# Routing in single steps inside the first attention, keys in the combining stage, values from 128-row tiles

### What does this kernel compute?

```python
x = x + tanh(g_xattn[0]) * cross_attention0(layernorm(x), ctx)   # 8 heads of 128, every query against all 616 keys
x = x + tanh(g_ffn[0])   * routed_experts0(layernorm(x))         # 8 experts, top 2, capacity 320 slots each
x = x + tanh(g_xattn[1]) * cross_attention1(layernorm(x), ctx)   # 16 heads of 64, a batch's queries against its 77 keys
x = x + tanh(g_ffn[1])   * dense_experts1(layernorm(x))          # 8 experts, all tokens, mixed by two softmaxes
...
# routed_experts0: place of a token in its expert, in order of tokens
logits = clip(xf @ Wr); top_v, top_i = top_k(logits, 2)
oh = experts[:, None] == arange(E)
pos = sum(cumsum(oh, axis=0) * oh, axis=-1) - 1
kept = pos < cap
xe[experts, pos] = xf[tokens]            # scatter of rows; those with pos >= cap are dropped
```

### Which lines change?

The routing of the first three pairs of token tiles is cut into single steps, and each step is placed at one unit of the attention's later turns; the fourth pair's routing stays in the dispatch. The attention's loop is unrolled, and GpSimd no longer copies queries. The top two experts are found by the engine's own top-eight and index instructions. The sixteen key jobs move from the dispatch to the combining stage. Values are made from ten jobs of up to 128 context rows (five tiles, two halves) in place of sixteen of 77 rows; four of the ten are made in the dispatch and stored at the start of the first experts, six stay in the combining stage. Some of the second attention's buffers now share memory with the folded weights.

```diff
+def route_address(eng, own, g, p):
+    ...
+    own(eng.tensor_scalar(r.base[:, :, at], by_k, float(CAP), None, ALU.mult))
+    own.need()
+    own(eng.tensor_tensor(r.where_to[:, :, at], r.pos[:, :, at], r.base[:, :, at], ALU.add))
+    own.need()
+    own(eng.tensor_tensor(r.where_to[:, :, at], r.where_to[:, :, at], r.over[:, :, at], ALU.add))
+    own.need()
+    eng.tensor_copy(r.scatter_at[:, :, at], r.where_to[:, :, at]).then_inc(r.at_done, 1)
+def route_scatter(pool, g, t, k):
+    pool.wait_ge(r.at_done, t // PAIR + 1)
+    pool.indirect_dma_start(out=g.expert_in, ..., in_=r.xn[:, t, :], ...).then_inc(r.scattered, 16)
...
 attention0:
+    def steps(engine_step):
+        for n in range(TURNS * UNITS + DRAIN):
+            engine_step(n // UNITS, n % UNITS)
+    def routed(turn):
+        return turn - 1 if 0 < turn < TURNS else None
+    def late(turn):
+        return turn - 2 if turn > 1 else None
 pool, step(turn, s), behind the unit's normalisation:
+    if p is not None:                       # p = routed(turn)
+        if s == 10: route_power(pool, g, p)
+        if s in (11, 12): route_normalise(pool, g, p * PAIR + s - 11)
+    if p is not None and turn < TURNS:      # p = late(turn)
+        if s == 3: route_expert(pool, g, p)
+        if s == 6: route_counted(pool, g, p)
+        if s == 7: route_seen(pool, own, g, p)
+        if s == 13: route_address(pool, own, g, p)
+        if s in (14, 15): route_scatter(pool, g, p * PAIR, s - 14)
+        if s in (1, 2) and p > 0: route_scatter(pool, g, p * PAIR - 1, s - 1)
 pe, behind the unit's products:
+    s == 13: route_turn (two transposes); s == 15: route_logits; s == 8: route_count (of the pair before)
 act:
+    s == 14: route_copy
 dve, behind the unit's reciprocal:
+    s == 5: x += gate * attention;  s in (6, 7): route_stats;  s == 8: route_moments;  s == 9: route_variance
+    of the pair before, s == 0: route_clip;  1: route_top;  2: route_index;  4: route_choose
+                        s == 10: route_places;  11: route_sum;  12: route_over
...
 dispatch:
-    WQ, WK, WV, QK, K = 0, 1, 2, 3, 4
-    JOBS = VO + 2
+    WQ, WK, WV, QK, QK_B, VO, VO_B = range(7)
+    VALUES = 7
+    JOBS = VALUES + EARLY_VALUES            # EARLY_VALUES = 4
 pool:
+    for k in range(TOPK): route_scatter(pool, g, t - 1, k)          # t = 4
+    route_power(pool, g, last_pair)
+    for i in range(PAIR * TOPK): route_scatter(pool, g, t + i // TOPK, i % TOPK)
     pool.tensor_tensor(wo_s.lo, wo[:], f32(wo_s.hi), ALU.subtract).then_inc(wo_lo, 1)
-    for t in range(TT):
-        for k in range(TOPK):
-            pool.indirect_dma_start(out=g.expert_in, ...)
+    for i in range(PAIR * TOPK): route_scatter(pool, g, t + i // TOPK, i % TOPK)      # t = 6
...
 experts0, sp:
+    for n in range(EARLY_VALUES):
+        store_values(sp, g, n)
     turns(step, sp)
...
 combine:
-    JOBS = 2 * B
+    VALUES = VALUE_JOBS - EARLY_VALUES      # 10 - 4
+    JOBS = VALUES + H1                      # six value jobs, then sixteen key jobs
 dve:
+    def keys_low(first, last):
+        for j in range(VALUES + first, VALUES + last):
+            ps, to = keys(j)
+            dve.wait_ge(hi_done, j + 1)
+            dve.tensor_tensor(to.lo, ps, f32(to.hi), ALU.subtract).then_inc(lo_done, 1)
+    AFTER = (0, 0, 0, 2, 4, 7, 10, 13)
     for t in range(TT):
+        keys_low(AFTER[max(t - 1, 0)], AFTER[t])
         dve.wait_ge(got[t], 16 * TOPK)
...
     layernorm_variance(dve, moments, var_eps).then_inc(var_done, 1)
+    keys_low(AFTER[-1], H1)
```

More of the change, by code:

```diff
@@ L126, in __call__, with __init__, need @@
         return instruction
+class Own:
+    def __init__(self, eng, steps):
+        self.eng, self.steps = eng, steps
+    def __call__(self, instruction):
+        self.steps.n += 1
+        return instruction.then_inc(self.steps.sem, 1)
+    def need(self):
+        if self.steps.n:
+            self.eng.wait_ge(self.steps.sem, self.steps.n)
 def layernorm_stats(dve, step, x, stats, moments, tiles=range(TT)):
@@ L336, in prepare0, with tiles_of, route_stats, route_moments @@
     g.spent = c.sems
+PAIR = 2
+def tiles_of(p):
+    return slice(p * PAIR, (p + 1) * PAIR)
+def route_stats(dve, own, g, t):
+    own(dve.bn_stats(g.stats[:, t, :], g.x[:, t, :]))
+def route_moments(dve, own, g, p):
+    own.need()
+    for t in range(p * PAIR, (p + 1) * PAIR):
+        last = dve.bn_aggr(g.moments[:, t, :], g.stats[:, t, :])
+    own(last)
+def route_variance(dve, own, g, p):
+    own.need()
+    dve.tensor_scalar(g.route.var[:, tiles_of(p)], g.moments[:, tiles_of(p), 1], EPS, None,
+                      ALU.add).then_inc(g.route.var_done, 1)
@@ new lines, in route_turn, with route_copy, route_logits @@
+def route_turn(pe, g, p):
+    r = g.route
+    pe.wait_ge(r.xn_done, PAIR * (p + 1))
+    for i in range(PAIR):
+        last = pe.transpose(r.turned_ps[:, i * P:(i + 1) * P], r.xn[:, p * PAIR + i, :], g.ident[:])
+    last.then_inc(r.turned, 1)
+def route_copy(act, g, p):
+    r = g.route
+    act.wait_ge(r.turned, p + 1)
+    act.copy(r.xnT[:], r.turned_ps).then_inc(r.turned_out, 1)
+def route_logits(pe, g, p):
+    r = g.route
+    pe.wait_ge(r.wr_loaded, 16)
+    pe.wait_ge(r.turned_out, p + 1)
+    for i in range(PAIR):
+        last = pe.matmul(r.logits_ps[:, i, :], r.xnT[:, i * P:(i + 1) * P], r.wr[:], start=True, stop=True)
+    last.then_inc(r.logits_done, 1)
@@ new lines, in route_clip, with route_top, route_index @@
+def route_clip(dve, g, p):
+    r = g.route
+    dve.wait_ge(r.logits_done, p + 1)
+    dve.tensor_scalar(r.logits[:, tiles_of(p), :], r.logits_ps, 1e4, -1e4, ALU.min, ALU.max).then_inc(r.clipped, 1)
+def route_top(dve, own, g, p):
+    r = g.route
+    dve.wait_ge(r.clipped, p + 1)
+    for t in range(p * PAIR, (p + 1) * PAIR):
+        last = dve.max(r.top[:, t, :], r.logits[:, t, :])
+    own(last)
+def route_index(dve, own, g, p):
+    r = g.route
+    own.need()
+    for t in range(p * PAIR, (p + 1) * PAIR):
+        last = dve.max_index(r.index[:, t, :], r.top[:, t, :], r.logits[:, t, :])
+    last.then_inc(r.best_done, 1)
@@ new lines, in route_expert, with route_choose @@
+def route_expert(eng, g, p):
+    r = g.route
+    eng.wait_ge(r.best_done, p + 1)
+    eng.tensor_copy(r.expert[:, tiles_of(p), :], r.index[:, tiles_of(p), 0:TOPK]).then_inc(r.expert_done, 1)
+def route_choose(dve, g, p):
+    r = g.route
+    at = tiles_of(p)
+    dve.wait_ge(r.expert_done, p + 1)
+    for k in range(TOPK):
+        last = dve.tensor_tensor(r.chosen[:, k, at, :], r.lane[:],
+                                 r.expert[:, at, k:k + 1].to_broadcast([P, PAIR, E]), ALU.is_equal)
+    last.then_inc(r.chosen_done, 1)
@@ new lines, in route_counted, with route_seen @@
+def route_counted(eng, g, p):
+    r = g.route
+    at = tiles_of(p)
+    eng.wait_ge(r.chosen_done, p + 1)
+    eng.tensor_tensor(r.counted[:, at, :], r.chosen[:, 0, at, :], r.chosen[:, 1, at, :],
+                      ALU.add).then_inc(r.counted_done, 1)
+def route_seen(eng, own, g, p):
+    r = g.route
+    eng.wait_ge(r.counted_done, p + 1)
+    if p > 0:
+        eng.wait_ge(r.seen_done, p)
+    own(eng.tensor_tensor(r.seen[:, p + 1, :], r.counted[:, p * PAIR, :], r.counted[:, p * PAIR + 1, :], ALU.add))
+    own.need()
+    eng.tensor_tensor(r.seen[:, p + 1, :], r.seen[:, p + 1, :], r.seen[:, p, :], ALU.add).then_inc(r.seen_done, 1)
@@ new lines, in route_places, with route_sum, route_over @@
+def route_places(dve, g, p):
+    r = g.route
+    dve.wait_ge(r.pos_done, p + 1)
+    for k in range(TOPK):
+        last = dve.tensor_tensor(r.places[:, k], r.pos_ps(p), r.chosen[:, k, tiles_of(p), :], ALU.mult)
+    last.then_inc(r.read_done, 1)
+def route_sum(dve, own, g, p):
+    r = g.route
+    dve.wait_ge(r.read_done, p + 1)
+    own(dve.tensor_reduce(r.pos[:, :, tiles_of(p)], r.places[:], AX.X, ALU.add))
+def route_over(dve, own, g, p):
+    r = g.route
+    at = tiles_of(p)
+    own.need()
+    dve.tensor_scalar(r.over[:, :, at], r.pos[:, :, at], float(CAP), float(1 << 16),
+                      ALU.is_ge, ALU.mult).then_inc(r.placed, 1)
@@ new lines, in route_scatter, with alloc_routing, pos_ps @@
+def route_scatter(pool, g, t, k):
+    r = g.route
+    pool.wait_ge(r.at_done, t // PAIR + 1)
+    pool.indirect_dma_start(
+        out=g.expert_in, out_offset=bass.IndirectOffsetOnAxis(ap=r.scatter_at[:, k, t:t + 1], axis=0),
+        in_=r.xn[:, t, :], in_offset=None, bounds_check=SLOTS - 1,
+        oob_is_err=False).then_inc(r.scattered, 16)
+def alloc_routing(core, g):
+    class Route:
+        pass
+    r = g.route = Route()
+    r.wr = core.sb("wr0", [D, E])
+    r.xn, r.xnT = core.sb("xn0", [P, TT, D]), core.sb("xn0T", [D, PAIR * P])
+    r.var, r.rstd = core.sb("ln_var1", [P, TT]), core.sb("ln_rstd1", [P, TT])
+    r.gated_bias = core.sb("gated_bias0", [P, D])
+    r.earlier, r.ones = core.sb("earlier", [P, P], BF16), core.sb("ones_bf", [P, P], BF16)
+    r.lane = core.sb("lane", [P, PAIR, E])
```

(231 more changed lines are left out.)

263 lines of the change are left out of this document (122 added, 141 removed).

### What did one profiled run look like?

One profiled execution on the slowest core, in us unless ns is written; L12 is line 12 of the kernel. 1 busy time (PEld: TensorE's weight loads), 2 busy tenths in 40 slices (PEclk: granted clock), 3 DMA queues, 4 the chain that ended last, 5 costly groups with the idle time before them and its releaser, 6 DMA issues. The chain is left out here.

```text
span 555.6 us, 9593 instructions
## 1 busy us (share of the span) xinstructions
PE 488.8 (88%) x2996; PEld 427.7 (77%) x2996; DVE 403.0 (73%) x792; ACT 321.7 (58%) x691; POOL 259.3 (47%) x226
## 2 busy tenths in 40 slices
PE   8879999999999789479997955976578999999996
PEld 5869999999999678468885624876556788888885
DVE  3768888788888688558893355899649677777776
ACT  3657666666666434467762645677247565656552
POOL 0615565655655325545553743877502444345510
PEclk9889999999999957879997986999779999999999
DMA  8121000000000130135512785332000423332101
GB/s 242 51 64 32 1 2 2 1 0 0 0 0 0 39 114 33 62 92 166 174 47 74 223 227 158 91 97 87 2 0 17 125 88 96 94 94 85 46 3 38
DMA packets 48775, 38.45 MB, mean 69 GB/s; under 512 B 4070, under 2 KB 41510, under 8 KB 48742
## 3 DMA queue, kind: packets, MB, share of 16 engines
q1 hardware_dynamic: 42733, 33.19, 20.2%
q10 hardware_dynamic: 4984, 2.75, 1.9%
q0 software_dynamic: 1024, 2.10, 1.3%
HBM read 28.76 MB, written 9.27 MB: 68 GB/s over the span
## 5 line engine op out<-in xcount | busy, mean ns | idle before, releaser
L425 POOL TENSOR_TENSOR sb_weights<-sb_weights,sb_rden 128x616 f32<-128x616 f32 x64 | 77.7, 1214 | 65.9 <-DVE sb_rden L526 65.9
L1738 DVE TENSOR_TENSOR sb_fhidden<-sb_fsilu,ps_all 128x512 f32<-128x512 f32 x64 | 43.9, 685 | 31.8 <-ACT sb_fsilu L1668 28.4
L1546 POOL TENSOR_TENSOR sb_fws_lo<-sb_expert_w,sb_fws_hi 128x512 fp32r<-128x512 f32 x22 | 33.9, 1540 | 66.5 <-ACT sb_fws_hi L1543 65.7
L513 DVE TENSOR_REDUCE sb_neg_max<-ps_all 128x1 f32<-128x616 f32 x64 | 51.1, 799 | 12.6 <-PE ps_all L80 12.3
L1668 ACT ACTIVATE sb_fsilu<-ps_all 128x512 f32<-128x512 f32 x64 | 38.1, 597 | 32.8 <-PE ps_all L80 32.3
L501 ACT ACTIVATE sb_weights<-ps_all,sb_neg_max 128x616 f32<-128x616 f32 x64 | 50.6, 790 | 5.6 <-DVE sb_neg_max L513 5.2
L78 PE MATMUL ps_all<-sb_xn2T_hi,sb_fws_hi 128*128 128x512 f32 x128 | 51.3, 401 | 2.8 <-DVE sb_fhidden L1738 2.7
L1725 DVE TENSOR_TENSOR sb_fhid_lo<-sb_fhidden,sb_fhid_hi 128x512 fp32r<-128x512 f32 x64 | 53.0, 827 | 0.8 <-ACT sb_fhid_hi L1656 0.7
L79 PE MATMUL ps_all<-sb_xn2T_lo,sb_fws_hi 128*128 128x512 f32 x128 | 50.2, 392 | 0.0
L80 PE MATMUL ps_all<-sb_xn2T_hi,sb_fws_lo 128*128 128x512 f32 x128 | 50.1, 392 | 0.0
L1656 ACT CAST sb_fhid_hi<-sb_fhidden 128x512 fp32r<-128x512 f32 x64 | 39.5, 617 | 15.3 <-DVE sb_fhidden L1738 15.3
(11 more groups left out here) (298 smaller groups left out, 1594.2 us busy)
## 6 DMA issues: line engine op xcount, KB each, us to landing
sb_expert_w<-in_L_ffn_W_dram SPq DMA_DIRECT2D x24, 256.0 KB, 3.3
values<-sb_vstage SPq DMA_DIRECT2D x16, 308.0 KB
sb_vraw<-values SPq DMA_DIRECT2D x8, 576.0 KB, 4.2
sb_spread<-mix SPq DMA_DIRECT2D x8, 512.0 KB, 4.8
sb_expert_w<-in_L_ffn_w_gate_dram SPq DMA_DIRECT2D x8, 256.0 KB, 4.3
sb_expert_w<-in_L_ffn_w_up_dram SPq DMA_DIRECT2D x8, 256.0 KB, 4.7
sb_expert_w<-in_L_ffn_w_down_dram SPq DMA_DIRECT2D x8, 256.0 KB, 5.5
expert_in<-sb_zeros SPq DMA_DIRECT2D x8, 160.0 KB, 7.8
```

Source lines behind the costliest of these rows:

```text
L425: pool.tensor_tensor(w, w, rden[:, u % 4:u % 4 + 1].to_broadcast([P, KEYS]), ALU.mult).then_inc(norm_done, 1)
L513: dve.tensor_reduce(neg_max[:, s % 2:s % 2 + 1], scores(s), AX.XY, ALU.max, negate=True).then_inc(max_done, 1)
L1738: dve.tensor_tensor(hidden[u % 2][:], silu[u % 2][:], up_bank(u, 1), ALU.mult).then_inc(mult_done, 1)
```

### How long did it take before?

| | before |
|---|---|
| median of 3 runs | 557.33 us (556.96 to 558.25) |
| the profiled execution's own time | 557.31 us |
| its span in the profile | 555.6 us |
| PE busy | 488.8 us, 88% |
| VectorE (DVE) busy | 403.0 us, 73% |
| ScalarE (ACT) busy | 321.7 us, 58% |
| GpSimd (POOL) busy | 259.3 us, 47% |
| mean granted TensorE clock | 0.931 |

### Faster or slower?

The kernel now needs 1.2% more time.

The time after is 563.28 us (median of 4 runs, 562.17 to 566.5), against 557.79 us for the kernel before in the same comparison: the ratio is 1.0119, with a 95% interval of 1.0085 to 1.0153. The change makes the kernel 1.2% slower. The profiled execution took 563.56 us, with a span of 561.8 us.

What follows compares the result with a forecast made beforehand. The prediction took TensorE to bound the first attention and a chain ending in GpSimd's scatters the dispatch. 16 us less in the dispatch and 8.5 more (6, 1.5, 1) took 7.5 off 557.3: 549.8 us, range 542 to 556.

Steps and rivals of the forecast that it cites:

- the dispatch: Dispatch after the first attention: scatters leave its end, TensorE's value products end it at about 217 us; 16 us less.
- the early stores of values stand in the queue before the third expert's weights: 1.5 us: Head of the first experts: early value stores are queued ahead of the third expert's weights, costing 1.5 us.
- the combining stage, "1 us longer": Combining stage: last gather lands some 3 us sooner, but thirteen subtractions between VectorE's steps cost over 10 us; 1 us longer.
- the attention, "6 us in all": First attention: TensorE's added transposes, logits and counts, plus GpSimd steps longer than a unit's slack, cost 6 us.
- units stalled by 0.4 us each: First attention, rival: routing steps waiting on other engines stall 64 units, 26 us back, about 567 us; chance of slower 0.10.

### Why was the prediction wrong?

The forecast was 549.8 us, 7.5 less than before, with a range of 542 to 556; the kernel took 563.28.

Right: the dispatch. The forecast took 16 us off it, because the scatters would leave its end and TensorE's value products would set it. It fell from 45.08 to 27.98 us, by 17.1, with the last scatter issued 11 us ahead of the stage's end and the value copies at its end.

The step that failed: "the early stores of values stand in the queue before the third expert's weights: 1.5 us". The forecast gave no working for this term. The mechanism was the right one and its size was off by 7 us: the stage of the first experts grew by 8.5 us. Ten stores took the queue 13.97 us to issue, the weights left it 14.3 us into the stage in place of 2.7, and TensorE, ScalarE and VectorE stood still for about 8 us. With the stores put behind the loads, and nothing else changed, the stage was back at 63.25 us (63.35 before the change) and the kernel took 554.7 us, 0.4% less than before the change. This is the main cause: the place of ten stores in a queue makes the change a loss. What made the term so large is the shape of the stores. A job of 128 context rows is stored in pieces that end where a batch of 77 rows ends, so pieces of 51, 76, 26 and 25 rows come up. With those of 51, 76 and 25 rows stored as two each, still ahead of the loads, the block took 9.61 us to issue, the stage grew by 3.8 us, and the kernel took 555.98. An estimate from these two blocks (13.97 less 8.5, 9.61 less 3.8): some 5.5 to 5.8 us of issuing cost the stage nothing, and the forecast's 1.5 us would have fitted a block of about 7.

Also mis-sized: the combining stage, "1 us longer". It grew by 7.4 us. The forecast counted the key products' subtractions on VectorE and credited earlier gathers, but left out that the last value copies wait for one of four staging buffers behind the same slow stores, and that the keys stand behind those copies on ScalarE: with six buffers the stage was 3.4 us shorter. Some 4 us of growth are left then, and VectorE, which after the fourth token tile only alternates subtractions and combining steps, is what ends it; that these 4 us come from the subtractions alone is read from the trace and was not tried by itself.

Right in size, half wrong in kind: the attention, "6 us in all". It ended 6.7 us later. But the forecast put this on the units, as TensorE's added work and GpSimd's long steps, and the units (a head and 128 queries each) cost 2.5 us. The drain behind the last unit cost 5.5 (the preparation, 1.35 us shorter, hid part of it). Most of that was a copy for the routing that stood ahead of the last unit's normalisation on GpSimd and waited for VectorE: with the copy moved behind the normalisation the drain was 3.8 us shorter, the attention ended 2.8 us earlier, and the kernel took 560.29 us. That the sum of 6 came out near the 6.7 is therefore luck in good part. The last 1.7 us of the drain's growth were not tried.

The other side that the forecast named, units stalled by 0.4 us each, did not happen: 2.5 us over 63 units are 0.04 us each, and PE was busy for all of a 12 us stretch with routing steps in it. With the stores behind the loads, six staging buffers and the copy behind the normalisation, all at once, the kernel took 549.27 us. That this is the forecast's 549.8 is in part luck: in that run the attention ended 3.0 us later than before (forecast 6), the first experts took 0.1 us longer (1.5) and the combining stage 4.8 (1). The dispatch gave what the forecast said; the price lay in waits that the forecast had named too small or not at all.

### What carries over to other kernels?

The queue of the stores issued them in program order and the loads only after them, so a store that nobody waits for belongs behind the loads that somebody waits for. Price such a block by how long the queue takes to issue it, not by its bytes: the same bytes took 13.97 or 9.61 us here. When tiles are recut, look at the row counts of the transfers that result: cutting the pieces of 51 and 25 rows in two is what brought the first figure to the second. When small steps are threaded through a pipeline, check its drain by itself, where the last unit has no other unit's work to hide a wait.

### What did the runs show of the hardware?

Stores in more pieces were faster: 2.1 MB in ten issues, with pieces of 51, 26 and 25 rows beside those of 77, took the queue 13.97 us; with the 51 as 48 and 3 rows and the 25 as 16 and 9, fourteen issues took 9.61.

An idle gap of 2.44 us on TensorE cost more than itself. Behind it the granted clock fell from 1.00 to 0.50, and the last row of fifteen products took 3.4 us, where it had taken 2.1 before the change. With the gap gone (the routing's copy behind the normalisation) the clock stayed at 1.00 and the row took 2.1 us again. Behind the 8.7 us gap in the first experts the clock was low as well, 0.53 in 246 to 249 us.
